# Gated delta attention: small TensorE products with 64 weight columns, and the block spreads on VectorE

**Profiler page.** How to read it: one execution, slowest core, us unless ns; L and a number is a source line. 1 busy time by engine, 2 the same in 40 slices (tenths; PEclk the granted TensorE clock), 3 DMA queues, 4 the chain that set the end, 5 groups by cost and what they waited for, 6 DMA issues and landing times. The chain is left out here.

```text
span 4053.0 us, 63292 instructions
## 1 busy us (share of the span) xinstructions
PE 3572.4 (88%) x21232; PEld 2882.9 (71%) x21232; DVE 2382.7 (59%) x4984; ACT 1827.0 (45%) x4163; POOL 1357.2 (33%) x1263
## 2 busy tenths in 40 slices
PE   5628999999999999999999999999999999999765
PEld 3425777777777777777777777777777777777643
DVE  5455656666666566666656666656565666665345
ACT  2114555454455444544455544445554544544121
POOL 2503333333333333333333333323333333333123
PEclk8858999899999899999989999989999999998687
DMA  7710000000000000000000000000000000000186
GB/s 274 258 72 26 27 31 31 29 30 30 25 31 31 26 31 31 28 31 23 31 26 31 31 31 28 31 23 31 26 31 31 31 28 26 29 31 18 54 298 234
DMA packets 65770, 219.54 MB, mean 54 GB/s; under 512 B 11969, under 2 KB 21185, under 8 KB 65729
## 3 DMA queue, kind: packets, MB, share of 16 engines
q1 hardware_dynamic: 59584, 200.14, 14.4%
q0 software_dynamic: 6144, 18.88, 1.5%
HBM read 177.83 MB, written 41.16 MB: 54 GB/s over the span
## 5 line engine op out<-in xcount | busy, mean ns | idle before, releaser
L1003 POOL TENSOR_TENSOR attn_pow_blocks<-attn_pow_t,c_bd 128x512 f32<-128x512 f32 x320 | 443.7, 1386 | 1305.3 <-DVE attn_pow_t L1197 954.7
L1288 PE MATMUL ps<-xn_t,attn_w_qkvz 128*128 (+1 forms) x1536 | 747.6, 610 | 19.2 <-DMA attn_w_qkvz<-in_w_qkvz 16.8
L1342 PE MATMUL ps<-attn_pow_inv,attn_pow_blocks 128*128 128x64 f32 (+1 forms) x5120 | 686.2, 290 | 42.8 <-DVE attn_pow_blocks L1144 42.8
L1342 PEld LDWEIGHTS ps<-attn_pow_inv,attn_pow_blocks 128*128 128x128 f32 x5120 | 659.1, 208 | 59.0 <-DVE attn_pow_blocks L1144 50.9
L1173 DVE SCALAR_TENSOR_TENSOR attn_conv_out<-ps,attn_conv_w,attn_conv_out 128x511 f32<-128x511 f32 (+2 forms) x768 | 572.6, 746 | 105.9 <-ACT attn_conv_out L1044 87.8
L1144 DVE TENSOR_TENSOR attn_pow_blocks<-attn_pow_t,c_bd 128x512 f32<-128x512 f32 x320 | 476.1, 1488 | 2.2
L1121 ACT ACTIVATE attn_w<-ps,attn_c 128x128 f32<-128x128 f32 x512 | 175.0, 366 | 623.7 <-PE ps L1383 623.3
L1288 PEld LDWEIGHTS ps<-xn_t,attn_w_qkvz 128*128 128x128 f32 x1536 | 267.4, 194 | 213.2 <-issue 207.3
L1249 DVE SCALAR_TENSOR_TENSOR x<-ps,attn_out_rms,x 128x256 f32 (+1 forms) x512 | 235.9, 482 | 271.6 <-PE ps L1410 265.2
L1410 PE MATMUL ps<-attn_w_out,attn_out_gated 128*128 128x256 f32 x1024 | 357.5, 511 | 2.4 <-DVE x L1249 2.4
L1410 PEld LDWEIGHTS ps<-attn_w_out,attn_out_gated 128*128 128x128 f32 x1024 | 261.4, 263 | 51.4 <-issue 3.8
(11 more groups left out here) (235 smaller groups left out, 6711.8 us busy)
## 6 DMA issues: line engine op xcount, KB each, us to landing
attn_w_qkvz<-in_w_qkvz SPq DMA_DIRECT2D x64, 768.0 KB, 4.3
attn_decay_rows<-decay_rows SPq DMA_DIRECT2D x64, 512.0 KB, 3.7
chosen_rows<-ffn_gx SPq DMA_DIRECT2D x16, 1536.0 KB, 19.3
ffn_gu_w<-in_gate_up SPq DMA_DIRECT2D x32, 768.0 KB, 6.9
ffn_gu_w<-chosen_rows SPq DMA_DIRECT2D x32, 768.0 KB, 7.2
attn_w_out<-in_w_out SPq DMA_DIRECT2D x64, 256.0 KB, 2.6
ffn_dn_w<-in_down SPq DMA_DIRECT2D x32, 384.0 KB, 9.0
token_rows<-ffn_xn_and_weights SPq DMA_DIRECT2D x2, 2048.0 KB, 20.4
```

What stands on the lines that cost most here:

```text
L1003: pool.tensor_tensor(BDT[:, 0:NC, :].rearrange("p c (b i) -> p c b i", b=NB), bc(PT[:, 0:NC, :].unsqueeze(2), shc), bc(cst["bd"][:, :].rea ...
L1288: last = nc.tensor.matmul(ps[:, b, :], W[:, a, c * P:(c + 1) * P], XNT[:, a, bass.ds((s // HQK) * SEQ, SEQ)], start=a == 0, stop=a == DH - 1)
L1342: last = nc.tensor.matmul(LEVEL[:, lo:hi, t, :], BDT[:, t, :], PU[:, lo:hi, t, :], start=True, stop=True)
```

**Timings so far.**

| | before |
|---|---|
| median of 3 runs | 4067.36 us (4059.93 to 4075.06) |
| profiled execution | 4054.88 us, span 4053.0 us |
| TensorE matmul busy | 3572.4 us, 88% |
| TensorE weight load busy | 2882.9 us, 71% |
| VectorE busy | 2382.7 us, 59% |
| ScalarE busy | 1827.0 us, 45% |
| GpSimd busy | 1357.2 us, 33% |
| mean granted TensorE clock | 0.902 |

**Task.**

```python
qkv = silu(causal_conv(x @ W_qkvz, 4 taps))         # q, k, v per head; z is the gate
g, beta = cumsum(-exp(A_log) * softplus(a + dt_bias)), sigmoid(b)
decay = exp(g_i - g_j) for i >= j
M = strictly_lower((k * beta) @ k.T * decay)
T = inverse(I + M)                                   # per chunk
for chunk in chunks:                                 # the state runs through
    v_new = T @ (v * beta) - (T @ (k * beta * exp(g))) @ state
    out = (q * exp(g)) @ state + ((q @ k.T) * decay) @ v_new
    state = state * exp(g_last) + (k * exp(g_last - g)).T @ v_new
y = norm_w * rmsnorm(out) * silu(z) @ W_out          # q and k are normed too
```

**Change tried.** The products of `level`, `x1`, `y1`, `lengths` and `sums` become two each, with weight columns 0 to 63 and 64 to 127, whose outputs go to PSUM partitions 0 to 63 and 64 to 127; `x1` and `y1` stream only the 32 columns that each half needs. `x2` and `f` stay one product each, with 64 weight columns, and their outputs alternate between the two halves of the partitions, so `x2_copy` and `f_copy` become two ScalarE instructions each. VectorE does the spread of both heads, ahead of the add to the inverse, and GpSimd none. The orders of the engines' work change too.

```diff
 ORDERS = {
     "PE": """
-        dmat.a x1 v_turn dmat.b y1 proj.0 x2 f proj.1 wx.0.b wx.0.a aw.0.b aw.0.a level.0 kq.1.a kq.1.b proj.2
-        wx.1.b wx.1.a level.1 aw.1.a aw.1.b proj.3 kq.2.a kq.2.b wx.2.a wx.2.b aw.2.b aw.2.a kq.3.b kq.3.a
-        level.2 wx.3.b wx.3.a proj.4 aw.3.a aw.3.b level.3 proj.5 sums k_turn lengths level.4 wout.0 wout.1 gram
+        dmat.a x1 v_turn dmat.b y1 proj.0 x2 proj.1 f wx.0.b wx.0.a aw.0.b aw.0.a level.0 kq.1.a kq.1.b proj.2
+        wx.1.a wx.1.b aw.1.a aw.1.b level.1 kq.2.b kq.2.a proj.3 wx.2.b wx.2.a aw.2.b aw.2.a kq.3.b kq.3.a
+        level.2 wx.3.b wx.3.a proj.4 aw.3.b aw.3.a proj.5 level.3 sums k_turn lengths level.4 wout.0 wout.1 gram
         wout.2 wout.3""".split(),
     "ACT": """
-        place_t place decay.a x1_copy v_scale decay.b y1_copy yt_copy x2_copy tap.0 extract f_copy wx.0.b wx.0.a
-        pow.0 tap.1 wx.1.a tap.2 wx.1.b pow.1 square.0 tap.3 wx.2.b wx.2.a wx.3.a pow.2 wx.3.b silu square.1
+        place place_t decay.a x1_copy decay.b v_scale y1_copy tap.0 x2_copy yt_copy extract f_copy wx.0.b wx.0.a
+        tap.1 pow.0 wx.1.a tap.2 wx.1.b square.0 pow.1 wx.2.b wx.2.a tap.3 pow.2 wx.3.a wx.3.b silu square.1
         pow.3 silu_z k_copy""".split(),
     "DVE": """
-        y1_turn nn conv.0 prep aw.0.a aw.0.b kq.1.a kq.1.b level.0 conv.1 aw.1.a gate.0 aw.1.b level.1 kq.2.a
-        kq.2.b conv.2 aw.2.b aw.2.a kq.3.b kq.3.a conv.3 level.2 attn gate.1 level.3 rs lengths level.4 evict.0
+        nn y1_turn conv.0 prep aw.0.b aw.0.a conv.1 kq.1.a kq.1.b level.0 aw.1.a gate.0 aw.1.b conv.2 kq.2.b
+        kq.2.a level.1 aw.2.b aw.2.a kq.3.a kq.3.b conv.3 level.2 gate.1 level.3 rs lengths attn level.4 evict.0
         evict.1""".split(),
     "POOL": """
-        conv_w rows within spread.0 spread.1 qe spread.2 spread.3 gates squares spread.4 root length""".split(),
+        conv_w rows within qe gates squares root length""".split(),
 }
...
                     elif name == "x2_copy":
                         act.wait_ge(x2_done, n + 1)
-                        nc.scalar.activation(X2[P // 2:P, 0:HC * 2 * BLK], ps[P // 2:P, 4, :], ACT.Copy).then_inc(x2_copied, 1)
+                        for g in range(2):
+                            last = nc.scalar.activation(X2[HALF[1], g::2, :], PAIR[HALF[g], :, :], ACT.Copy)
+                        last.then_inc(x2_copied, 1)
...
-                nc.vector.tensor_tensor(BDT[:, NC:HC, :].rearrange("p c (b i) -> p c b i", b=NB),
-                                        bc(PT[:, NC:HC, :].unsqueeze(2), shc),
-                                        bc(cst["bd"][:, :].rearrange("p (b i) -> p b i", b=NB).unsqueeze(1), shc),
-                                        ALU.mult).then_inc(bd_ready[1], 1)
+                for h in range(2):
+                    of = slice(h * NC, (h + 1) * NC)
+                    nc.vector.tensor_tensor(BDT[:, of, :].rearrange("p c (b i) -> p c b i", b=NB),
+                                            bc(PT[:, of, :].unsqueeze(2), shc),
+                                            bc(cst["bd"][:, :].rearrange("p (b i) -> p b i", b=NB).unsqueeze(1), shc),
+                                            ALU.mult).then_inc(bd_ready[h], 1)
...
                             nc.vector.transpose(flat(PT[:, :, :]), flat(PU[:, 0, :, :])).then_inc(turned, 1)
+                            spread(m, c + 1)
                         if c:
                             ins = nc.vector.tensor_tensor(PU[:, 1, :, :], PU[:, 1, :, :], LEVEL[:, 1, :, :], ALU.add)
                             ins.then_inc(added, 1)
-                        if c < LEVELS - 1:
-                            spread(m, c + 1)
...
-                        for h in (1, 0):
+                        for h in range(2):
                             pe.wait_ge(bd_ready[h], LEVELS * m + c + 1)
                             for t in range(h * NC, (h + 1) * NC):
-                                last = nc.tensor.matmul(LEVEL[:, lo:hi, t, :], BDT[:, t, :], PU[:, lo:hi, t, :],
-                                                        start=True, stop=True)
+                                for g in range(2):
+                                    last = nc.tensor.matmul(LEVEL[HALF[g], lo:hi, t, :], BDT[:, t, HALF[g]], PU[:, lo:hi, t, :],
+                                                            start=True, stop=True)
...
                         for t in range(HC):
-                            last = nc.tensor.matmul(WORK[:, t, :], NF[p][:, t, :], VE[:, t, :], start=True, stop=True)
+                            for g in range(2):
+                                last = nc.tensor.matmul(LOW[HALF[g], t, :], NF[p][:, t, HALF[g]],
+                                                        VE[:, t, g * BLK:(g + 1) * BLK], start=True, stop=True)
                         last.then_inc(x1_done, 1)
...
                         for t in range(HC):
-                            last = nc.tensor.matmul(WORK[:, t, :], NF[p][:, t, :], WA[:, t, :], start=True, stop=True)
+                            last = nc.tensor.matmul(PAIR[HALF[t % 2], t // 2, :], NF[p][:, t, HALF[1]], WA[:, t, :], start=True, stop=True)
                         last.then_inc(x2_done, 1)
...
                             for t in range(NC):
-                                last = nc.tensor.matmul(SUMS[:, h * NC + t:h * NC + t + 1], OSQ[:, h, t * P:(t + 1) * P],
-                                                        cst["ones"][:, 0:1], start=True, stop=True)
+                                for g in range(2):
+                                    last = nc.tensor.matmul(SUMS[HALF[g], h * NC + t:h * NC + t + 1],
+                                                            OSQ[:, h, t * P + g * P // 2:t * P + (g + 1) * P // 2],
+                                                            cst["ones"][:, 0:1], start=True, stop=True)
```

More of the change, by code:

```diff
@@ L816, in attention @@
         VE, X1, WA = (sb(n, [P, HC, 2 * BLK]) for n in ("inv_even", "low_1", "inv_64"))
-        X2 = sb("low_2", [P, (HC + 1) * 2 * BLK])
+        X2 = sb("low_2", [P, HC, 2 * BLK])
         YN, YT = (sb(n, [P, HC, BLK]) for n in ("inv_low", "inv_low_t"))
@@ L842, in attention @@
         GPV = ps[:, 2:4, :].rearrange("p b (c k i) -> p (b c) k i", c=2, k=2)
-        WORK = ps[:, 4, :].rearrange("p (c i) -> p c i", c=HC)
+        LOW = ps[:, 4, 0:HC * BLK].rearrange("p (c i) -> p c i", c=HC)
+        PAIR = ps[:, 4, 0:HC * BLK].rearrange("p (c i) -> p c i", c=HC // 2)
+        HALF = (slice(0, P // 2), slice(P // 2, P))
         LEVEL = ps[:, 4, :].rearrange("p (c k i) -> p k c i", c=HC, k=2)
@@ L956, in _ @@
             shc = [P, NC, NB, BLK]
-            for t in (VV, VE, X1, WA, YN):
+            for t in (VV, VE, X1, WA, YN, X2):
                 pool.memset(t[:, :, :], 0.0).then_inc(tiles_zero, 1)
-            pool.memset(X2[:, :], 0.0).then_inc(tiles_zero, 1)
             pool.wait_ge(small_in, 32)
@@ L1000, in body @@
                                            pattern=[[0, 2], [0, NC], [1, P]], channel_multiplier=-1).then_inc(em_ready, 1)
[L1001 to L1004, removed]
-                                           bc(cst["bd"][:, :].rearrange("p (b i) -> p b i", b=NB).unsqueeze(1), shc),
-                                           ALU.mult).then_inc(bd_ready[0], 1)
                     elif name == "qe":
@@ L1102, in body @@
                         act.wait_ge(x1_done, n + 1)
-                        quads(X1, WORK, [(1, 0, 1, 0), (3, 1, 3, 1)]).then_inc(x1_copied, 1)
+                        quads(X1, LOW, [(1, 0, 1, 0), (3, 1, 3, 0)]).then_inc(x1_copied, 1)
                     elif name == "y1_copy":
                         act.wait_ge(y1_done, n + 1)
-                        quads(WA, WORK, [(1, 0, 1, 0)], -1.0)
-                        quads(YN, WORK, [(1, 0, 1, 0), (3, 0, 3, 1)], -1.0).then_inc(y1_copied, 1)
+                        quads(WA, LOW, [(1, 0, 1, 0)], -1.0)
+                        quads(YN, LOW, [(1, 0, 1, 0), (3, 0, 3, 0)], -1.0).then_inc(y1_copied, 1)
                     elif name == "yt_copy":
@@ L1112, in body @@
                         act.wait_ge(x2_done, n + 1)
-                        nc.scalar.activation(X2[P // 2:P, 0:HC * 2 * BLK], ps[P // 2:P, 4, :], ACT.Copy).then_inc(x2_copied, 1)
+                        for g in range(2):
+                            last = nc.scalar.activation(X2[HALF[1], g::2, :], PAIR[HALF[g], :, :], ACT.Copy)
+                        last.then_inc(x2_copied, 1)
                     elif name == "f_copy":
                         act.wait_ge(f_done, n + 1)
-                        nc.scalar.activation(VV[0:P // 2, :, P // 2:P], WORK[0:P // 2, :, :], ACT.Copy, scale=-1.0
-                                             ).then_inc(vv_ready, 1)
+                        for g in range(2):
+                            last = nc.scalar.activation(VV[HALF[0], g::2, HALF[1]], PAIR[HALF[g], :, :], ACT.Copy, scale=-1.0)
+                        last.then_inc(vv_ready, 1)
```

(12 more changed lines are left out.)

**Effect.** Faster: a run takes 8.9% less time than it did.

The changed kernel takes 3704.76 us (median of 4 runs, 3698.81 to 3709.7) against 4063.64 us before (4 runs): ratio 0.9115, 95% interval 0.9086 to 0.9144. Its profiled execution took 3706.89 us, with a span of 3705.2 us and a mean granted clock of 0.888.

A forecast was written before the change was run, and what follows sets the result against it. TensorE was taken to bound the attention steps, busy 50.9 of 54.0 us. About 11 us a step saved, a third taken back, left 7.2 us over 62 steps, about 450 us: 4067 - 450 = 3617, say 3620 us, range 3440 to 3790.

The forecast's parts named there:

- The cause of the gain: Attention's small TensorE products: weight loads set the pace; 64-column halves load and stream side by side, 1.9 to about 1.0 us.
- Its size: TensorE, each attention step: nine doubled groups save 8.1 us, x2 and f 2.8 us, about 11 us together.
- What waits take back: Copies on ScalarE and VectorE between attention products: shorter products hide less; a third taken back, leaving 7.2 us a step.
- VectorE's spreads: Spreads in attention: VectorE takes GpSimd's half, two halves about 1.4 us against 1.66 for one, so pays nothing more.
- The clock: Granted clock in attention: shorter streams may keep it up, longer waits may bring it down; no size given.
- The risk of a slower kernel: Doubled attention groups: pairs do not overlap, 2.9 us each, nine add 9 us a step, 4310 us; slower 0.05.

**Why the prediction was right, and where its steps were off.**

- **The cause of the gain.** The main step was that 128-column weight loads set the pace of the small products, and that two 64-column products in different halves of the array load and stream side by side. This is what the kernel gained by: the split alone, with everything else as before, took 3651.57 us against 4058.48, and the rest of the change without the split 4019.68 us. For the nine groups whose products were doubled it is the overlap and not the width: with the same products, but all of one half ahead of the other, the group y1 took 1.84 us and not 1.12, nearly the 1.89 us of before. For x2 and f, whose number of products stayed, the narrower weights alone brought x2 from 1.89 to 0.97 us, and the alternation the rest, to 0.69. The kernel before held a hint of this: an expert group with 64-column weights touched four load records in an early slice of 0.05 us, where the level touched one. In later slices both touched two, so the loads alone were thin evidence.
- **Its size.** Some 11 us less TensorE work a step was forecast. Counted at full speed it was 7.6 us, so this term was mis-sized by nearly a third. The forecast took 0.9 us off each doubled group (1.9 to 1.0; the two sums over ones took only 1.84) and 1.4 us off x2 and f each. At full speed, from its start to the start of the next group, a level took 1.77 us before and 1.08 after (medians), which is 0.69 less; a part of the 1.9 us had overlapped with the next group. x2 and f lost about 1.2 us each (f took 1.83 us before, x2 takes 0.62 after). And the groups around them grew: one of the products that make the decay matrices, counted in the same way, went from 0.86 to 0.95 us.
- **What waits take back.** A third of the saving was taken off, 3.8 us a step, since shorter products hide fewer copies. Of the 469 us of work saved, 121 did not reach the end, 26% or 2.0 us a step: 100 us of new idle time, and 21 us since 42 us more pass at half speed. So the term was too big by nearly half, and its mechanism was only half named. A part of the idle time is a wait for no copy: TensorE stands 2.2 us at the head of each loop of two steps, 65.5 us in 30 passes. It does so in every kernel with the split that ran and in neither without it. With it come 295 or 297 instruction packets in place of 22, so the wait goes with the loop's code being brought in again; no run removed it, so what it costs was not measured apart.
- **VectorE's spreads.** They were forecast to cost VectorE nothing, since each half alone takes 0.69 us where it took 1.66 beside GpSimd. That held: a spread takes 0.69 us in the changed kernel, and VectorE is busy for 2335.7 us and not 2382.7. The spreads gained 46 us: split and spreads together took 3605.17 us, the split alone 3651.57.
- **The orders.** The prediction gave the changed orders no price. This is the term that was missing. They cost 100 us (3605.17 with the old orders, 3704.76 with the new), and a single move undoes 87 of them: `f` directly behind `x2`, and the projection behind it, took 3617.7 us. That kernel waits as long as the changed one (311 and 303 us idle in the attention), but 344 us pass at half speed and not 546. Of these 202 us, 133 lie in the 10 us from the start of `f`, where the changed kernel waits 1.8 us behind `f` and then runs single products, and the other kernel, which waits ahead of `f`, runs a projection first. Why the granted clock falls behind the one and not behind the other stays open.
- **The clock.** It was said that the clock could move the time either way. It did: half speed took 504 us of the attention before, 546 after, 266 with the split, the spreads and the old orders, and 1067 with four of the groups back at 128 columns, a kernel that took 4123.7 us with only 153 us more work than the changed one.
- **The risk of a slower kernel,** that short pairs do not overlap, did not come true: the pairs overlap even with one moving column, 1.10 us for 32 records.

The forecast of 3620 us was 85 us too low, inside its range of 3440 to 3790. That it came so near is in part luck: 11 us in place of 7.6 counts some 210 us of work saved too much, and 3.8 us in place of 2.0 takes some 110 us too much back. The two errors pull against each other. In the kernel with the old orders, at 3605 us, the errors cancel almost fully: 462 us of work were saved, 131 us more were idle, and 119 us came back from a higher clock, which leaves 450 us in the attention.

**What to carry to other kernels.**

Products whose weight load is longer than their stream can be cut in two with 64 weight columns, alternating between the halves of the array: 2.00 us became 1.15 us here, and only while neighbours are in different halves. To price such a cut, count a group from its start to the start of the next one, not by its own duration. Afterwards, compare the half-speed time beside busy and idle time: two kernels with nearly the same idle time differed by 87 us by where one projection stood. Change the order of work in a run of its own; here it hid 100 us of the gain.

**What the runs showed of the hardware that was not expected.**

- One slice of 0.05 us of a level whose halves alternate touches up to ten matmul and seven load records:

```profile
2014.15:2014.20 0.05, 0.05 (x10) 0.05 (x7) 1.00 0.00 0
```

- 32 records take 1.10 us with one moving column and 1.15 us with 64. The Trainium skill (TensorEngine Tiling (Array Packing), Instruction Overhead) says that a product with one moving column is as long as one with 60; the two rows agree to within 0.05 us.
- TensorE's loop of two steps has 320 products before, 400 in the kernel with four groups back at 128 columns and 464 after. In the traces a pass is 616, 776 and 904 matmul records and as many load records (24 of the products are transposes, with one record of each kind; the others have two). There were 22 instruction packets in the first kernel, and 295 and 297 in the others, so the loop's code was brought in again in each pass there. The Trainium skill (Runtime: NRT & Kernel Launch, Instruction fetch mechanics) says that TensorE's instruction memory holds 2048 instructions and is refilled in blocks of 16 KiB. The block agrees with 4.87 MB in 297 packets. As an estimate by that page, if a record is an instruction and a loop stays as long as it fits, 1552 and also 1808 records should have stayed; the packets show that they did not. The page also says that a taken branch whose target lies outside the current window of two pages forces a fetch. The first kernel's loop has 1232 records, more than two blocks of 256 instructions if a record is one, and its 22 packets hold no fetch in each pass.
- A kernel can have less TensorE work than another and still be slower: the kernel with four groups back at 128 columns has 2672 us of it at full speed against 2988 before, and takes 4123.7 us against 4058.48. It is idle for 108 us more, and 563 us more at half speed cost it 282 us.
